# New token shares for the four roles, a third buffer for attention tiles, and another branch order

**Trace summary.** The page is one execution under the profiler, slowest core; times in us unless marked ns, Lnnn a source line. Parts: engine busy times, 40 slices in busy tenths (PEclk is TensorE's granted clock), DMA queues, the critical chain, the costliest instruction groups (busy, mean ns, idle before and its releaser), DMA issues.

```text
span 2693.7 us, 39955 instructions; the slowest of 8 cores (2614.7 to 2693.7 us)
## 1 busy us (share of the span) xinstructions
PE 2596.6 (96%) x15046; PEld 1465.6 (54%) x15046; DVE 872.0 (32%) x1425; ACT 553.9 (21%) x819; POOL 125.7 (5%) x232
## 2 busy tenths in 40 slices
PE   5999999999999999999689999999999999999998
PEld 2645544444444444444346666666666666666665
DVE  1234263657677675767570000000000000000000
ACT  2100000444444444444450000000000000000000
POOL 1000000000000000000000000000000000000000
PEclk9999999999999999999899999999999999999999
DMA  9988486633333443323748777777768877776773
GB/s 161 172 180 165 66 168 124 127 59 69 52 74 69 76 79 60 69 51 74 121 89 203 149 141 143 142 138 146 142 138 193 178 141 149 143 151 136 155 141 71
DMA packets 219481, 330.42 MB, mean 123 GB/s; under 512 B 130528, under 2 KB 184416, under 8 KB 194656
## 3 DMA queue, kind: packets, MB, share of 16 engines
q0 software_dynamic: 42976, 219.58, 48.0%
q1 hardware_dynamic: 176288, 108.00, 14.1%
HBM read 493.60 MB, written 41.68 MB: 199 GB/s over the span
## 4 chain that ended last, share of the span: by engine, by line
PE 91%; DMA 3%; issue 2%; DVE 2%; SPq 1%; ACT 0%; DVEq 0%; POOL 0%; ACTq 0%; another core or an unknown queue 0%; POOLq 0%
PE pt L905 45%; PE pt L759 23%; PE pt L717 6%; PE pt L699 5%; PE pt L792 4%; PE pt L857 4%; DMA wk<-wk 1%; PE pt L869 1%; DMA sc_a<-aout 1%; SPq L603 1%; DMA r_attnT<-sc_a 1%; PE pt L912 1%; PE pt L813 1%; DVE rinv L1167 1%; PE pt L656 0%
## 5 line engine op out<-in xcount | busy, mean ns | idle before, releaser
L759 PE MATMUL pt<-r_xn,wqb 128*128 128x512 bf16 (+1 forms) x3072 | 658.0, 369 | 0.1
L905 PE MATMUL pt<-r_attnT,wr 128*128 128x352 bf16 (+1 forms) x4096 | 636.7, 316 | 3.2 <-DMA r_attnT<-sc_a 3.2
L905 PE MATMUL pt<-r_xn,wr 128*128 128x352 bf16 (+1 forms) x4096 | 636.0, 316 | 0.0
L905 PEld LDWEIGHTS pt<-r_attnT,wr 128*128 128x128 bf16 x4096 | 401.2, 98 | 228.2 <-issue 3.5
L905 PEld LDWEIGHTS pt<-r_xn,wr 128*128 128x128 bf16 x4096 | 401.0, 98 | 225.6 <-issue 0.9
L759 PEld LDWEIGHTS pt<-r_xn,wqb 128*128 128x128 bf16 x3072 | 302.8, 99 | 333.9 <-issue 13.7
L1204 DVE TENSOR_TENSOR res<-osum,res 128x352 f32<-128x352 f32 (+1 forms) x128 | 63.1, 533 | 1212.7 <-ACT osum L1362 1212.4
L1167 DVE RECIPROCAL rinv<-rinv 128x128 f32<-128x128 f32 (+1 forms) x384 | 317.6, 871 | 76.5 <-ACT rinv L1328 64.9
L1338 ACT ACTIVATE r_pb<-pt 128x1024 bf16<-128x1024 f32 (+2 forms) x336 | 292.8, 878 | 156.2 <-PE pt L792 114.0
L1362 ACT ACTIVATE osum<-pt,bias_s 128x352 f32<-128x352 f32 (+1 forms) x128 | 64.7, 557 | 1211.9 <-PE pt L912 1211.9
L792 PE MATMUL pt<-r_qb,r_kb 128*128 128x512 bf16 (+1 forms) x624 | 176.8, 359 | 21.5 <-ACT r_pb L1338 18.3
(11 more groups left out here) (103 smaller groups left out, 960.5 us busy)
## 6 DMA issues: line engine op xcount, KB each, us to landing
wr<-kern POOLq DMA_DIRECT2D x64, 1024.0 KB, 8.8
wr<-wo POOLq DMA_DIRECT2D x64, 1024.0 KB, 9.5
wqb<-wq POOLq DMA_DIRECT2D x32, 1024.0 KB, 9.9
res<-xo SPq DMA_DIRECT2D x96, 176.0 KB, 8.1
out<-res SPq DMA_DIRECT2D x96, 176.0 KB, 8.2
xt<-xtok SPq DMA_DIRECT2D x48, 256.0 KB, 3.8
r_xn<-xo POOLq DMA_DIRECT2D x8, 1440.0 KB, 13.9
sc_a<-aout SPq DMA_DIRECT2D x88, 128.0 KB, 2.8
```

Of the source, the lines that this page charges most:

```text
L759: mm = t.matmul(bank[:, 0:wide(c)], wqb[slot][:, dc, :], xn[:, dc, cols(c)], start=(dc == 0), stop=(dc == 31))
L905: mm = t.matmul(obank[r % 8][:, 0:a1 - a0], wr[R.pslot[w % 4]][:, dc, :], rhs, start=(m == 0 and dc == 0), stop=False)
```

**Starting point.**

| | us |
|---|---|
| median of 3 executions | 2701.49 (2699.68 to 2928.16) |
| profiled execution, its own time | 2695.31 |
| its span, slowest core (core 4, role 0) | 2693.7 |
| TensorE matmul busy on core 4 | 2596.6 (96%) |
| VectorE, ScalarE busy on core 4 | 872.0 (32%), 553.9 (21%) |
| L905, output stage, of that | 636.7 and 636.0 |
| L759, Q projection, of that | 658.0 |
| chain that ended last | PE 91%, DMA 3%, issue 2%, DVE 2% |

**Computes.**

```python
def reference(x, w_qkv, w_o, gate, kernel, bias, lora_A, lora_B, lora_A_shared, lora_B_shared):
    xn = _layernorm(x, axis=-1)
    # attention
    q, k, v = split(einsum('bsd,od->bso', xn, w_qkv))      # 32, 8 and 8 heads
    q, k = _apply_rope(q, cos, sin), _apply_rope(k, cos, sin)
    attn = softmax(causal(einsum('bhqd,bhkd->bhqk', q, repeat(k, 4)) / sqrt(128)))
    att = einsum('bso,do->bsd', einsum('bhqk,bhkd->bhqd', attn, repeat(v, 4)), w_o)
    # dense layer with LoRA, chosen by gate for each 1024 tokens
    ffn = matmul(xn, kernel) + bias + lora(xn, gate, ...)
    return x + att + ffn
```

**Patch.** Role 0 gives 32 tokens to role 2, and role 1 keeps its number of tokens but starts and ends 32 tokens earlier. With this the key tiles of role 0 go from 12 to 11 and its own tiles from 12 to 11, all of 128; the partial tiles of role 1 go from 96 and 96 tokens to one of 64 (the other is full); the first tile of role 2 goes from 32 to 64 tokens. The rounds of role 0 are both of 704 tokens. The aout tiles are three, the third in a free place that differs for role 0. The nested branches test the roles in the order 2, 1, 3, 0.

```diff
-NTOK = 1440
+NTOK = 1408
-ROLES = ((0, 1440), (1440, 2528), (2528, 3360), (3360, 4096))
+ROLES = ((0, 1408), (1408, 2496), (2496, 3360), (3360, 4096))
...
-        self.rounds = [(0, 736), (736, self.NT)] if no == 0 else [(0, self.NT)]
+        self.rounds = [(0, 704), (704, self.NT)] if no == 0 else [(0, self.NT)]
...
-    aout = [at(f"aout{i}", RD + 14 * KB + KB * i, [CH], BF16) for i in range(2)]
...
-    a_st = sems("a_st", 2)
+    a_st = sems("a_st", 3)
...
+        aout = [rt(f"aout{i}", RD + o * KB, [CH], BF16) for i, o in enumerate((14, 15, 30 if R.no == 0 else 17))]
...
             def normalise_attn(tile):
...
-                if tile >= 2:
-                    v.wait_ge(a_st[tile % 2], 16 * (tile // 2))
+                if tile >= 3:
+                    v.wait_ge(a_st[tile % 3], 16 * (tile // 3))
...
         def _(t):
...
-            with t.If_eq(role, 3):
-                programs[3][2](t)
+            with t.If_eq(role, 2):
+                programs[2][2](t)
             with t.Else():
-                with t.If_eq(role, 2):
-                    programs[2][2](t)
+                with t.If_eq(role, 1):
+                    programs[1][2](t)
                 with t.Else():
-                    with t.If_eq(role, 1):
-                        programs[1][2](t)
+                    with t.If_eq(role, 3):
+                        programs[3][2](t)
                     with t.Else():
                         programs[0][2](t)
```

More of the change, by code:

```diff
@@ L575, in store_a @@
                 s.dma_start(out=sc_a[tile // N, :, :, o:o + w],
-                            in_=aout[tile % 2][:, 0:4 * w].rearrange("p (h m) -> p h m", h=4)).then_inc(a_st[tile % 2], 16)
+                            in_=aout[tile % 3][:, 0:4 * w].rearrange("p (h m) -> p h m", h=4)).then_inc(a_st[tile % 3], 16)
             s.wait_ge(s_pass, R.NP)
@@ L600, in load_at @@
                 n = N * (k + 1)
-                for y in range(2):
-                    s.wait_ge(a_st[y], 16 * ((n + 1 - y) // 2))
+                for y in range(3):
+                    s.wait_ge(a_st[y], 16 * ((n + 2 - y) // 3))
                 s.dma_start(out=attnT[:, 4 * k:4 * k + 4, 0:b - a], in_=sc_a[k, :, :, a:b]).then_inc(at_ld[k], 16)
@@ L1171, in normalise_attn @@
                 v.wait_ge(s_rinv, 4 * (tile + 1))
-                if tile >= 2:
-                    v.wait_ge(a_st[tile % 2], 16 * (tile // 2))
+                if tile >= 3:
+                    v.wait_ge(a_st[tile % 3], 16 * (tile // 3))
                 n = four(tile)
-                v.tensor_tensor(aout[tile % 2][:, 0:n], avs[tile % 2][:, 0:n], rinv[tile % 2][:, 0:n], ALU.mult
+                v.tensor_tensor(aout[tile % 3][:, 0:n], avs[tile % 2][:, 0:n], rinv[tile % 2][:, 0:n], ALU.mult
                                 ).then_inc(s_norm, 1)
@@ L1431, in _ @@
             v.reg_load(role, i_role[0:1, 0:1])
-            with v.If_eq(role, 3):
-                programs[3][3](v)
+            with v.If_eq(role, 2):
+                programs[2][3](v)
             with v.Else():
-                with v.If_eq(role, 2):
-                    programs[2][3](v)
+                with v.If_eq(role, 1):
+                    programs[1][3](v)
                 with v.Else():
-                    with v.If_eq(role, 1):
-                        programs[1][3](v)
+                    with v.If_eq(role, 3):
+                        programs[3][3](v)
                     with v.Else():
@@ L1446, in _ @@
             s.reg_load(role, i_role[0:1, 0:1])
-            with s.If_eq(role, 3):
-                programs[3][4](s)
+            with s.If_eq(role, 2):
+                programs[2][4](s)
             with s.Else():
-                with s.If_eq(role, 2):
-                    programs[2][4](s)
+                with s.If_eq(role, 1):
+                    programs[1][4](s)
                 with s.Else():
-                    with s.If_eq(role, 1):
-                        programs[1][4](s)
+                    with s.If_eq(role, 3):
+                        programs[3][4](s)
                     with s.Else():
```

**Outcome.** Run time went down by 1.0%.

The kernel takes 2670.56 us (median of 4 runs) against 2700.59 us before (median of 4). The ratio is 0.9895, 95% interval 0.987 to 0.9921: 1% faster. One execution of each four was in a slower state of the chip (2781.51 and 2928.16 us); these are in the medians, but the ratios, the intervals and all later comparisons use fast executions only.

A forecast was written before the change was run, and what follows sets the result against it. The slowest role sets the time, each bound by TensorE: role 2's 2614.7 us plus 50 to 60 us gives about 2668 us. With the median 6 to 8 us above profiled spans, 2674 us was expected, range 2655 to 2690 us.

The forecast's parts named there:

- Role 2's 32 tokens: Role 2's output stage, Q and attention: the added tokens cost 50 to 60 us, giving about 2668 us.
- The rival: Role 2 grows in proportion to its tokens to 2715 us, kernel about 2722 us; no separate chance given.
- the third buffer and the branch order touch waits of a few us at most: Third aout buffer and order of the role branches: they affect only waits of a few us.
- The terms of the shares: Role 0's savings in output, Q, K and V and narrow attention steps, less new idle: 80 to 110 us.
- the key tile in K and V: Role 0's K and V: one key tile fewer, 65,536 columns, saves 28 us.
- narrow matmuls: Role 0's six narrow attention steps ending each head: 192 matmuls at 0.14 us go, saving 26 us.
- waits: Role 0's narrow attention steps: 24 row sums that waited 16.3 us drop out.
- new idle: Role 0's six wide attention steps now running without Q work: may take back 10 to 20 us.
- The floor: Roles 1 and 3 end near 2644 and 2642 us, which rules out much more gain.
- the allowance of 6 to 8 us: Whole kernel: the median before lies 6 to 8 us above the profiled spans, hence 2674 us expected.

**Why the prediction was right, and which terms were off.**

The main cause: the time is that of the slowest role. Before, that was role 0 at 2693.7 us; after, it is role 2 at 2668.0 us. The prediction expected role 0 to stop counting and role 2 to set the end at about 2668 us, and that is what happened. With the new shares alone, two buffers and the old branch order kept, the kernel took 0.9892 of the time before (interval 0.9869 to 0.9916), the same as the whole change with 0.9895. With the 32 tokens given to role 3 instead of role 2, role 0 was as short and the kernel took 2705.17 us, no gain at all.

Role 2's 32 tokens: 50 to 60 us were forecast, 52.9 measured. The output stage was to add 28 us at 0.43 ns a column and added 27.3. The remaining 25.6 us lie in Q and attention, where the columns were priced at 14 us for Q and 20 to 21 us for attention with its row sums. TensorE was indeed busy 30.2 us longer in the attention stage, but 5.5 us of that filled idle time, as the prediction had allowed for. When the 32 tokens were left out and role 2 had its old share, its span was 2616.7 us again, so the 53 us come from its own 32 tokens and not from contention between cores. The rival, by which role 2 would grow in proportion to its tokens to 2715 us, did not come: K and V, a third of its span and computed up to the same last token, took 818 us before and after, and the rest grew by 53 us where proportion would give 69 us, since in attention only the matmuls of its first tile became wider.

A matmul of 416 columns in the output stage took 178.8 ns before (366.2 us for 2048). The Trainium skill, page "TensorE: Matmul & The Clock Gate", section "Wait — 56ns, not 53.3ns?", puts matmuls that follow one another at N / 2.4 GHz plus about 2.5 ns at the full clock; for 416 columns that gives an estimate of 176 ns, with which this trace agrees within 2%.

Role 0: 80 to 110 us less were forecast, 99.6 measured on core 4 and 95.9 on core 0, but not all of it for the reasons given. The step that failed is the sentence that the third buffer and the branch order touch waits of a few us at most. With the new shares alone, two buffers and the old branch order kept, role 0 fell only by 69 to 71 us, to 2622.0 and 2624.7 us; the rest of the change brought it to 2597.0 and 2594.1 us. On core 4 the whole difference lies in the attention stage, which took 912.4 us with the shares alone and 881.3 us with the rest (from the first matmul of scores to the first of the output stage). With two buffers VectorE waits there for the store of an earlier attention tile: 15.6 us with the old shares, 13.6 of them at one place, and 30.7 us with the new ones, in seven waits. Six of the seven are for stores that landed in 2.3 us but were issued late, since the queue that issues them had reloads of Q ahead of them; the longest, 9.0 us, is behind one store that took 19.9 us. With the whole change 2.7 us are left. The profile before had this wait as 1% of its chain (DMA sc_a<-aout), with one piece of 24.74 us from issue to landing on core 0, 14.1 of which VectorE sat idle; the prediction passed over it.

The terms of the shares added up to 92 to 102 us: 28 for the output, 14 for Q, 28 for the key tile in K and V, 26 for narrow matmuls and 16 for waits, less 10 to 20 of new idle. With three buffers and the new order on both sides, the old and the new shares differ by 91.5 us on core 0 and 88.8 us on core 4 (2688.5 and 2682.9 us against 2597.0 and 2594.1 us), so the sum was a little high, and its parts were off both ways: on core 4 the stretch before the Q projection fell by 20.0 us, not 28, the output stage by 34.0 us, not 28, and Q and attention together by 34.8 us where 36 to 46 were set down. That the 99.6 us of core 4 lie within this sum is in part luck: 10.8 us of them are what the buffer and the order gave with the old shares. All this cost nothing in the forecast of the time, because role 0 no longer ends last.

The floor: roles 1 and 3 were to stay near 2644 and 2642 us. They ended at 2636.4 to 2639.7 and at 2643.1 to 2645.1 us; role 1 fell by 10 to 15 us where some 7 were forecast. When the 32 tokens were left out of the computation, with roles 1 to 3 at their old shares, roles 1 and 3 set the end together at 2644.4 and 2644.2 us, and the kernel took 2646.1 us. With such shares for roles 1 and 3 the change could not have won more than about 2% by any treatment of role 0.

The median: 2674 us was forecast and 2670.56 measured. The step that was mis-sized is the allowance of 6 to 8 us between a profiled span and the median, which came out as 2.6 us. In an execution the time is 1.5 to 1.7 us above its own slowest span. The rest was the scatter of role 0, whose slowest span lay between 2693.1 and 2700.7 us in seven further executions of the kernel before; role 2, which sets the end now, lay between 2667.3 and 2670.0 us in three of the change.

That the rest of the change also matters to the kernel when role 0 is the slowest was shown: with the old shares the third buffer and the branch order took the kernel to 0.9957 of the time before (interval 0.9937 to 0.9978). The two were not run apart, so that the buffer does it is argued and not shown. It rests on the waits at the store (15.6 us before, 7.6 us with the third buffer and the old shares, on core 4), on the branches, in which role 0 comes last before and after, and on the spans of role 2, whose place in the branches changed and whose span did not (2615 us).

**What to carry to other kernels.**

When cores hold different shares, read the span of every role first: a transfer of work is worth the distance to the next slowest role after the transfer, and the receiver's price can be summed from the columns that its matmuls gain. Parts of a change that help a role which does not end last show nothing in the time, so judge them by that role's span. A wait that is small in the shares of a chain may be one long stall, and a change of shares can add others: look at each of its pieces, and at what the issuing queue had ahead of a transfer that came late, before calling it negligible.

**What the runs showed of the hardware.**

A small store can take as long as the large loads around it. With the new shares alone and two buffers, a 128 KB store of an attention tile landed in a median of 2.3 us on core 4, but one took 19.9 us. These are the windows before, during and after that store (window, length, busy us and instruction count of TensorE, its weight loads, VectorE, ScalarE and GpSimd, granted TensorE clock, DMA share, GB/s):

```profile
1275.00:1287.30 12.30, 6.71 (x100) 3.99 (x96) 10.33 (x18) 5.47 (x9) 3.82 (x5) 0.98 0.96 104
1287.30:1307.30 20.00, 9.52 (x59) 4.70 (x59) 8.81 (x12) 6.79 (x10) 0.53 (x1) 0.76 0.94 194
1307.30:1317.00 9.70, 7.65 (x25) 3.82 (x26) 8.30 (x13) 5.12 (x7) 0.00 (x0) 0.65 0.12 28
1317.00:1327.00 10.00, 9.70 (x46) 4.88 (x45) 8.90 (x14) 5.57 (x8) 0.00 (x0) 1.00 0.06 13
```

While the store is under way the DMA engines are 94% busy at 194 GB/s, with loads of LoRA and output weights of 1 MB each issued around it, and right after it 12%. That the store queued behind these loads is read from this coincidence; no run moved the loads. TensorE was idle for half of that time, and its mean granted clock was 0.76 in it and 0.65 in the 9.7 us behind it, a mean of its two levels (1.2 and 2.4 GHz), before it was full again. With the whole change, and so with three buffers, TensorE was busy for 16.48 of the 20 us around the slowest store; its clock was 0.83 there and full in the next 10 us. So the waits were paid a second time: over the attention stage the same matmuls kept TensorE busy for 849.65 us at a mean clock of 0.98 with two buffers, and for 841.69 us at 1.00 with three, 8 us of the 31 between the two.
